# A fused state-space, attention and routed feed-forward block: summing the two products of every second chunk on GpSimd, and moving scratch and evictions

## What was changed

In chunks 1, 3, 5 and 7 GpSimd adds `w2` to `w1` and TensorE multiplies only the sum, so these chunks have 32 matmuls and not 64. All GpSimd products have 512 elements. A matmul still has 32 moving columns, but a chunk's output is spread over a whole bank with a stride. ScalarE keeps two of the four copies per chunk, and VectorE takes the other two. The first half's mean, square, variance and scale are placed elsewhere among the chunks. In the first projection the low weights are used ahead of the low x. In the second norm, mean, variance and Newton scratch lie in PSUM, and ScalarE writes the normed rows from a scale and an offset.

```diff
+POOL_SUMS = (1, 3, 5, 7)
@@ def out_at(k):
-        return banks[:, OUT_BANK[k % 2], 0:SC * CB * NA // 2]
+        return banks[:, OUT_BANK[k % 2], :].rearrange("p (q r x) -> p q r x", q=SC // 2, r=2)
+    def leaving(k, odd_s, odd_a):
+        src = out_at(k)[odd_s * NB:(odd_s + 1) * NB, :, 0, :].rearrange("p q (c a e) -> p q c a e", c=CB, e=2)[:, :, :, :, odd_a]
+        dst = M.H[odd_a * NB:(odd_a + 1) * NB, :, :, chunk(k)].rearrange("p a c (q e) -> p q c a e", e=2)[:, :, :, :, odd_s]
+        return dst, src
@@ GpSimd
-                for c in range(CB):
-                    ins = ptt(out=w[k % NW][:, :, c, :], in0=spread(G[:, c, chunk(k)], 2, NA),
-                              in1=E[:, :, chunk(k)].rearrange("p a s -> p s a"), op=ALU.mult)
+                ins = ptt(out=w[k % NW][:, :, :, :], in0=spread(G[:, :, chunk(k)].rearrange("p c s -> p s c"), 3, NA),
+                          in1=spread(E[:, :, chunk(k)].rearrange("p a s -> p s a"), 2, CB), op=ALU.mult)
+            if k in POOL_SUMS:
+                link(ins)
+                ins = ptt(out=w1[k % NW][:, :, :, :], in0=w1[k % NW][:, :, :, :], in1=w2[k % NW][:, :, :, :], op=ALU.add)
@@ VectorE
+        def leave_odd(k):
+            dve.wait_ge(filled, k + 1)
+            for odd_a in range(2):
+                ins = nc.vector.tensor_copy(*leaving(k, 1, odd_a))
+            ins.then_inc(freed_odd, 1)
@@
-            if k == NCH // 2 + 1:
+            if k == NCH - 2:
                 mean_off(0)
-        scale(0)
+            if k == NCH - 1:
+                scale(0)
+            if k:
+                leave_odd(k - 1)
+        leave_odd(NCH - 1)
@@ ScalarE
-            for odd_s in range(2):
-                for odd_a in range(2):
...
-                    ins = nc.scalar.copy(dst, src)
+            for odd_a in range(2):
+                ins = nc.scalar.copy(*leaving(k, 0, odd_a))
@@
-            if k == NCH - 2:
-                square(0)
...
+            if k == NCH - 3:
+                square(0)
+            if k == NCH - 2:
                 nc.scalar.activation(M.spare[:, :], M.phase[:, 0:1], ACT.Sqrt)
-        root(0)
+                root(0)
@@ TensorE
                 pe.wait_ge(freed, k - 1)
+                pe.wait_ge(freed_odd, k - 1)
...
-                for n, w in enumerate((w1, w2)):
+                sources = (w1,) if k in POOL_SUMS else (w1, w2)
+                for n, w in enumerate(sources):
@@
-            if k == NCH - 2:
+            if k == NCH - 3:
                 pe.wait_ge(squared, 1)
                 average(M.sq, 0, var_at, varied)
@@ the projections
-                    h, d, part = int(name[3]), m % DK, m // DK
+                    h, d, part = int(name[3]), m % DK, ((0, 2, 1) if name == "VA.0" else (0, 1, 2))[m // DK]
...
-        pe.wait_ge(M.freed, NCH - 1)
         project("VA.0", 0, DK)
@@ the second norm
+    mv = banks[:, T_BANK[0], 0:2 * CB].rearrange("p (c k) -> p c k", c=CB)
+    nwt = banks[:, T_BANK[0], 2 * CB:3 * CB]
+        def norm(c):
+            act.wait_ge(newton, 5 * c + 5)
+            nc.scalar.activation(xn[:, c, :], h2[:, c, :], ACT.Identity, scale=rec[:, c:c + 1], bias=off[:, c:c + 1]).then_inc(xn_ready, 1)
@@
-            stt(n, r, -0.5, r, ALU.mult, ALU.mult).then_inc(newton, 1)
-            stt(n, var, LN_EPS, n, ALU.add, ALU.mult).then_inc(newton, 1)
-            stt(r, n, 1.5, r, ALU.add, ALU.mult).then_inc(newton, 1)
-            ts(xn[:, c, :], h2[:, c, :], mv[:, c, 0:1], r, ALU.subtract, ALU.mult).then_inc(xn_ready, 1)
+            stt(n, var, LN_EPS, r, ALU.add, ALU.mult).then_inc(newton, 1)
+            stt(n, n, -0.5, r, ALU.mult, ALU.mult).then_inc(newton, 1)
+            stt(rec[:, c:c + 1], n, 1.5, r, ALU.add, ALU.mult).then_inc(newton, 1)
+            ts(off[:, c:c + 1], mv[:, c, 0:1], rec[:, c:c + 1], -1.0, ALU.mult, ALU.mult).then_inc(newton, 1)
```

More of the change, by code:

```diff
@@ L235, in s4d_and_norm @@
     parts, v_ready = sem("w_parts"), sem("v_ready")
-    filled, freed = sem("filled"), sem("freed")
+    filled, freed, freed_odd = sem("filled"), sem("freed"), sem("freed_odd")
     averaged, centred, squared, varied = sem("ln_averaged"), sem("ln_centred"), sem("ln_squared"), sem("ln_varied")
@@ L570, in leave @@
             act.wait_ge(filled, k + 1)
-            got = out_at(k).rearrange("p (q x) -> p q x", x=CB * NA)
-            for odd_s in range(2):
-                for odd_a in range(2):
[L574 to L577, removed]
-                    ins = nc.scalar.copy(dst, src)
+            for odd_a in range(2):
+                ins = nc.scalar.copy(*leaving(k, 0, odd_a))
             ins.then_inc(freed, 1)
@@ L621, in _ @@
                 sines(k + AHEAD)
-            if k == NCH - AHEAD - 1:
+            if k == NCH - 3:
+                square(0)
+            if k == NCH - 2:
                 nc.scalar.activation(M.spare[:, :], M.phase[:, 0:1], ACT.Sqrt)
-        root(0)
+                root(0)
         leave(NCH - 1)
@@ L658, in _ @@
                 pe.wait_ge(freed, k - 1)
+                pe.wait_ge(freed_odd, k - 1)
             for q in range(SC // 2):
-                at = out_at(k)[:, q * CB * NA:(q + 1) * CB * NA]
-                for n, w in enumerate((w1, w2)):
+                sources = (w1,) if k in POOL_SUMS else (w1, w2)
+                for n, w in enumerate(sources):
                     for e in range(2):
-                        ins = nc.tensor.matmul(at[e * NB:(e + 1) * NB, :],
-                                               V[k % NV][:, :, 2 * q + e], w[k % NW][:, 2 * q + e, :, :].rearrange("p c a -> p (c a)"),
-                                               start=(n == 0), stop=(n == 1), tile_position=(0, e * NB))
+                        cols_w = w[k % NW][:, 2 * q + e, :, :].rearrange("p c a -> p (c a)")
+                        ins = nc.tensor.matmul(out_at(k)[e * NB:(e + 1) * NB, q, 0, :], V[k % NV][:, :, 2 * q + e], cols_w,
+                                               start=(n == 0), stop=(n == len(sources) - 1), tile_position=(0, e * NB))
             ins.then_inc(filled, 1)
@@ L672, in _ @@
                 pe.wait_ge(freed, NCH // 2)
+                pe.wait_ge(freed_odd, NCH // 2)
                 average(M.H, 0, mean_at, averaged)
-            if k == NCH - 2:
+            if k == NCH - 3:
                 pe.wait_ge(squared, 1)
@@ L679, in last_average @@
             pe.wait_ge(freed, NCH)
+            pe.wait_ge(freed_odd, NCH)
             average(M.H, 1, mean_at, averaged)
@@ L693, in turn_h @@
                         ins.then_inc(turned, 1)
-        M.freed, M.last_average, M.last_variance, M.turn_h = freed, last_average, last_variance, turn_h
+        M.last_average, M.last_variance, M.turn_h = last_average, last_variance, turn_h
 def attention_and_ffn(nc, block, M, S, banks, weights, la_gate, lora_bt, base_b, out_b, out):
@@ L723, in attention_and_ffn @@
     h2 = M.h2
-    st, mv = R("ff_bn", [P, CB, 2, 6]), R("ff_mean_var", [P, CB, 2])
-    dev, rec, nwt = R("ff_deviation", [P, CB + 1]), R("ff_reciprocal", [P, CB]), R("ff_newton", [P, CB])
+    st, off = R("ff_bn", [P, CB, 2, 6]), R("ff_offset", [P, CB])
+    dev, first, rec = R("ff_deviation", [P, CB + 1]), R("ff_first_reciprocal", [P, CB]), R("ff_reciprocal", [P, CB])
     tri, lg, m8 = R("ff_earlier", [P, NE, NE]), R("ff_logits", [P, CB, NE]), R("ff_sorted", [P, CB, 8])
@@ L1171, in _ @@
         root(0)
+        norm(0)
         leave_normed(0)
@@ L1174, in _ @@
         root(1)
+        norm(1)
         weight_high(nc, act, M, S, 19)
@@ L1265, in normalise @@
             nc.vector.bn_aggr(out=mv[:, c, :], in_=st[:, c, :, :]).then_inc(bn, 1)
-            r, n, var = rec[:, c:c + 1], nwt[:, c:c + 1], mv[:, c, 1:2]
+            r, n, var = first[:, c:c + 1], nwt[:, c:c + 1], mv[:, c, 1:2]
             dve.wait_ge(rooted, c + 1)
             nc.vector.reciprocal(r, dev[:, c:c + 1]).then_inc(newton, 1)
-            dve.wait_ge(newton, 4 * c + 1)
-            stt(n, r, -0.5, r, ALU.mult, ALU.mult).then_inc(newton, 1)
-            dve.wait_ge(newton, 4 * c + 2)
-            stt(n, var, LN_EPS, n, ALU.add, ALU.mult).then_inc(newton, 1)
-            dve.wait_ge(newton, 4 * c + 3)
-            stt(r, n, 1.5, r, ALU.add, ALU.mult).then_inc(newton, 1)
-            dve.wait_ge(newton, 4 * c + 4)
-            ts(xn[:, c, :], h2[:, c, :], mv[:, c, 0:1], r, ALU.subtract, ALU.mult).then_inc(xn_ready, 1)
+            dve.wait_ge(newton, 5 * c + 1)
+            stt(n, var, LN_EPS, r, ALU.add, ALU.mult).then_inc(newton, 1)
+            dve.wait_ge(newton, 5 * c + 2)
+            stt(n, n, -0.5, r, ALU.mult, ALU.mult).then_inc(newton, 1)
+            dve.wait_ge(newton, 5 * c + 3)
+            stt(rec[:, c:c + 1], n, 1.5, r, ALU.add, ALU.mult).then_inc(newton, 1)
+            dve.wait_ge(newton, 5 * c + 4)
+            ts(off[:, c:c + 1], mv[:, c, 0:1], rec[:, c:c + 1], -1.0, ALU.mult, ALU.mult).then_inc(newton, 1)
         def normed_low(c):
```

## The computation

```python
# h: (16 batch, 128 channels as tokens, 1024 positions), computed from x per channel and 64 modes n
dtA = A * exp(log_dt);  Cc = x * B * (exp(dtA) - 1) / A            # complex
h = 2 * real(einsum('chn,hnl->chl', Cc, exp(dtA[:, :, None] * arange(1024))))
h = h + attention(layernorm(h))      # 32 heads, ALiBi, causal, w_qkv (3072, 1024), w_out (1024, 1024)
h = h + ffn(layernorm(h))            # base matmul 1024x1024, plus top 2 of 8 LoRA experts of rank 16
```

## The kernel as it stood

| | |
|---|---|
| time, median of 3 (lowest to highest) | 241.58 us (240.42 to 242.01) |
| the profiled execution: its time / span of its slowest core | 240.81 / 239.1 us |
| spans of all cores | 231.3 to 239.1 us |
| TensorE busy | 202.8 us (85%) |
| VectorE / ScalarE / GpSimd busy | 147.6 / 144.6 / 135.5 us |
| one chunk product of 256 elements (GpSimd, mean) | 803 ns |
| one eviction copy of 64x128 (ScalarE, mean) | 386 ns |
| one multiply by the decay, 128x1024 (VectorE, mean) | 1222 ns |

### Profiler output for the unedited kernel

The page is one execution under the profiler, slowest core; times in us unless marked ns, Lnnn a source line. Parts: engine busy times, 40 slices in busy tenths (PEclk is TensorE's granted clock), DMA queues, the critical chain, the costliest instruction groups (busy, mean ns, idle before and its releaser), DMA issues.

```text
span 239.1 us, 4653 instructions; the slowest of 8 cores (231.3 to 239.1 us)
## 1 busy us (share of the span) xinstructions
PE 202.8 (85%) x1711; PEld 174.2 (73%) x1711; DVE 147.6 (62%) x441; ACT 144.6 (60%) x347; POOL 135.5 (57%) x128
## 2 busy tenths in 40 slices
PE   0005853999999999999899799999999999969995
PEld 0002313799999898899679699999976788858895
DVE  4999999437242659501562577767758164998612
ACT  2499979489952649324927787778949805704000
POOL 2000009968993075998950699656897980882000
PEclk9999977785576799999999999999999999979999
DMA  6950004000082000546008957036049008100202
GB/s 138 315 177 0 0 0 175 3 0 3 4 263 90 0 3 0 173 121 236 1 3 252 329 164 312 1 99 256 3 152 379 5 0 300 51 3 0 88 3 88
DMA packets 4630, 25.05 MB, mean 105 GB/s; under 512 B 640, under 2 KB 1024, under 8 KB 2048
## 3 DMA queue, kind: packets, MB, share of 16 engines
q1 hardware_dynamic: 4608, 24.76, 30.1%
HBM read 23.71 MB, written 1.05 MB: 104 GB/s over the span
## 4 chain that ended last, share of the span: by engine, by line
PE 63%; DMA 8%; DVE 6%; ACT 5%; issue 3%; POOL 2%; SPq 0%; ACTq 0%; DVEq 0%; POOLq 0%
PE banks L894 20%; PE banks L665 12%; DMA w_raw<-weights 8%; PE banks L998 7%; PE banks L958 6%; PE banks L649 5%; ACT at_scores L1105 3%; PE banks L643 3%; PE banks L922 2%; POOL s_w L341 2%; PE banks L940 1%; PE banks L913 1%; DVE ff_normed L1277 1%; PE banks L1015 1%; PE banks L930 1%
## 5 line engine op out<-in xcount | busy, mean ns | idle before, releaser
L166 POOL TENSOR_TENSOR w_low<-w_raw,w_high 128x512 fp32r<-128x512 f32 x68 | 90.9, 1378 | 42.1 <-ACT w_high L158 42.1
L341 POOL TENSOR_TENSOR s_w<-s_g,s_e 128x256 f32<-128x256 f32 x32 | 24.5, 803 | 36.8 <-ACT s_e L553 33.2
L158 ACT CAST w_high<-w_raw 128x2048 fp32r<-128x2048 f32 x20 | 37.7, 1902 | 6.1 <-DMA w_raw<-weights 6.0
L665 PEld LDWEIGHTS banks<-s_w,s_v 128*64 128x64 f32 x512 | 29.3, 207 | 8.0 <-issue 8.0
L665 PE MATMUL banks<-s_w,s_v 128*64 128x32 f32 x512 | 29.8, 290 | 5.3 <-POOL s_w L341 5.3
L894 PE MATMUL banks<-x_high,w_low 128*128 128x256 f32 x128 | 33.0, 294 | 0.0
L894 PE MATMUL banks<-x_high,w_high 128*128 128x256 f32 x128 | 31.4, 282 | 0.0
L1105 ACT ACTIVATE at_scores<-at_scores,at_minima 128x128 f32<-128x128 f32 x64 | 24.8, 389 | 3.5 <-DVE at_minima L1202 3.5
L637 PE MATMUL banks<-mean_w 128*128 128x512 f32 x14 | 8.2, 752 | 20.8 <-DVE s_e L439 20.8
L894 PEld LDWEIGHTS banks<-x_high,w_low 128*128 128x128 f32 x128 | 24.3, 190 | 1.4 <-issue 1.2
L894 PEld LDWEIGHTS banks<-x_high,w_high 128*128 128x128 f32 x128 | 24.4, 191 | 0.1
(11 more groups left out here) (200 smaller groups left out, 435.7 us busy)
## 6 DMA issues: line engine op xcount, KB each, us to landing
w_raw<-weights SPq DMA_DIRECT2D x20, 1024.0 KB, 8.0
out<-ff_result SPq DMA_DIRECT2D x3, 256.0 KB, 2.1
ff_lora_a_gate<-la_gate SPq DMA_DIRECT2D x1, 544.0 KB, 9.6
at_out_b<-out_b SPq DMA_DIRECT2D x1, 512.0 KB, 4.4
ff_base_b<-base_b SPq DMA_DIRECT2D x1, 512.0 KB, 5.3
ff_lora_b<-lora_bt SPq DMA_DIRECT2D x1, 512.0 KB, 10.7
s_pack<-pack SPq DMA_DIRECT2D x1, 448.0 KB, 5.0
out<-ff_result SPq DMA_DIRECT2D x2, 128.0 KB, 1.7
```

The costliest lines, as they stand in the source:

```text
L158: nc.scalar.copy(M.high[k][:, :], M.raw[k][:, :]).then_inc(S.w_high, 1)
L166: ins = nc.gpsimd.tensor_tensor(out=M.low[k][:, piece], in0=M.raw[k][:, piece], in1=M.high[k][:, piece].bitcast(F32), op=ALU.subtract)
L341: ins = ptt(out=w[k % NW][:, :, c, :], in0=spread(G[:, c, chunk(k)], 2, NA), in1=E[:, :, chunk(k)].rearrange("p a s -> p s a"), op=ALU.mult)
L665: ins = nc.tensor.matmul(at[e * NB:(e + 1) * NB, :], V[k % NV][:, :, 2 * q + e], w[k % NW][:, 2 * q + e, :, :].rearrange("p c a -> p (c a) ...
```

## A guess before measuring

The prediction took TensorE's matmuls to bound the kernel in the chunks, where the change acts first. From 241.6 us it took 7 us for the chunks and 2 us for the second norm, giving 232.6 us, range 229.0 to 238.0 us.

## On the chip

| | before | changed |
|---|---|---|
| time, median (lowest to highest) | 241.15 us (240.42 to 242.01) | 234.16 us (231.89 to 235.64) |
| span of the slowest core in the profiled execution | 239.1 us | 232.2 us |
| spans of all cores, median | 235.6 us | 228.0 us |
| TensorE busy / matmuls | 202.8 us / 1711 | 194.9 us / 1583 |
| VectorE / ScalarE / GpSimd busy | 147.6 / 144.6 / 135.5 us | 151.1 / 140.3 / 139.1 us |

The account below looks back on a forecast made before the run.

Parts of the forecast that it names:

- Chunks bound by TensorE; 7 us less: In the chunks, half the matmuls of four chunks go, 4 x 1.85 = 7.4 us; chunks end about 7 us sooner.
- The start: At the start of the chunks, the first pair is ready earlier, gaining perhaps 1 us.
- a risk of a 1.5 us wait: After chunk 5, the squares' average may wait some 1.5 us for mean and square.
- GpSimd keeps up: In the chunks, GpSimd has 26 us of work from 36 us on and ends near 62 to 65 us, ahead of TensorE.
- The evictions: In the chunks, VectorE's load rises about 0.8 us a chunk to some 3.2, ScalarE's falls as much; neither exceeds TensorE's former time.
- The second norm, 2 us: Between 202 and 213 us, PSUM steps and a ScalarE copy close nearly all of TensorE's 2.2 us idle time: 2 us.
- The strong way to the other side: First projections, 80 to 104 us: clock stays near 0.67, about 10 us more; with 3 us chunk stalls, near 245 us.

## Review

### Why the prediction came out as it did

**The main cause.** The kernel is 7.0 us faster (234.16 against 241.15 us) because TensorE has 128 chunk matmuls fewer, where it was busy without a gap. With the sums taken out of the changed kernel, and all else left, it took 240.74 us: 6.6 of the 7.0 us are gone. But the sums are not enough. Alone in the kernel before they gave 238.72 us, a third of the gain. Most of the rest comes through with the new places of the first norm's average and scale: with those alone put back, the changed kernel took 237.52 us, 3.4 us more. The parts are not additive; each needs the other. With sums, shared copies and new places together the kernel before took 236.14 us, 5.0 us less than beside it. The last 2 us are not assigned by any run: longer products, the strided output, the order in the first projection and the second norm (0.4 us by the traces, below) are left, and scatter (the ratio's interval is 0.968 to 0.988).

**Chunks bound by TensorE; 7 us less.** The forecast was that half the matmuls of four chunks, 7.4 us of TensorE's time, come off the path. Right in size: TensorE's chunk matmuls took 7.4 us less, and the first projection starts 8.3 us earlier in the trace. The forecast priced the matmuls "at the clock of this stage, 0.67", and that condition does not hold. A chunk matmul takes 57 ns at a granted clock of 0.50, the 1.2 GHz level, and 54 ns at 1.00, the 2.4 GHz level, so the saving does not hang on the clock. The Trainium skill, "TensorE: Matmul & The Clock Gate", section "Wait — 56ns, not 53.3ns?", says that TensorE's sequencer runs at one rate whatever the array's clock, and that with hardware decoding off it needs about 62 ns per matmul, which bounds short ones. The trace agrees that the price is the same at either level; its 54 to 57 ns lie below the 62, and there the measurement decides. No run here shows which limit it is. The start was to gain perhaps 1 us and gained 0.2.

**What the forecast left out there.** It took the new places of the averages only as a risk of a 1.5 us wait. That wait was 0.5 us. It did not see that the shorter chunks make the norm's chain (average of the squares, root, scale) the last thing before the projection unless it is moved up. With the old places TensorE waited 1.5 us for `V` of chunk 6 (counted from 0) and 1.7 us for the scaled rows, and the squares' average took 3.8 us in place of 2.05, at half the clock. So the sum had the right total, with a condition that it did not name. In the changed kernel this average ran at a granted clock of 1.00, and that gave 1.7 us that the forecast had not counted.

**GpSimd keeps up.** Right. Forecast: 26 us of work, end at 62 to 65 us. (Its own terms, 1.25 us for a product or a sum, add up to 25 us.) Measured: 28.2 us, end at 64.1 us. The sums took 1.28 us each, close to the 1.25 forecast. The products of 512 elements took 1.62 us on average in the first two chunks and 1.37 us behind them, and not 1.25. Whether the longer products matter stays open: with them cut in two the first projection started 1.5 us later in the trace, but the time, 235.80 us, was within the scatter.

**The evictions.** VectorE's copies took 0.8 us a chunk, as forecast. Shared evictions without the new places brought nothing that can be told apart (ratio 0.987 beside 0.989). With them, taking the sharing back cost 1.4 us (235.55 us), which is not clear of the scatter.

**The second norm, 2 us.** This is the step that failed. TensorE idled 2.2 us before the second sequence's rows, and the forecast was: "small steps in PSUM and a copy of about 1.1 us on ScalarE should close nearly all of this gap". TensorE's gap of 2.2 us before the transpose did close. The norm's last part, from reciprocal to written rows, fell from 6.1 us (old norm in the changed kernel) to 2.3. But putting the old norm back cost only 0.2 us by the medians, which is not told apart from none. The next thing in line took the gain over: TensorE now waits 1.7 us for the gates of the first sequence, and they wait on VectorE behind the low part of the last weights, whose high part ScalarE makes after the norm. The forecast removed one wait and did not ask what the next matmul behind it waits for. How much is left shows best in the traces: from TensorE's first transpose of normed rows to the feed-forward's last 24 matmuls of 512 columns it is 22.5 us with the new norm (four of five traces; 22.7 in the fifth) and 22.95 us with the old (three traces), so 0.4 us.

**The strong way to the other side.** The risk named was that gaps between shorter chunks keep the clock low through the first projections. It did not come: between 80 and 104 us the granted clock was 1.00. But the clock did cost something later. On the slowest core a dip to 0.76 between 114 and 120 us, after TensorE had stood idle for 1.9 us while ScalarE made the first exponentials, cost 1.5 us in the first matmuls behind it (3.3 against 1.85 us for eight). The weight load ahead of that dip, on the chain both times, landed after 10.6 us where it had been 10.0. So the lead of 7.6 us at the end of the first projections was 5.5 us at the start of the output projection. By those last 24 matmuls of the feed-forward it was 6.9 us again: 0.4 us from the norm, and 1.0 us because the kernel before had a clock dip of its own there (0.55 between 212.2 and 216.0 us; 24 matmuls in 6.50 us where the next 24 of that size took 5.44).

**The sum.** 241.6 - 7 - 2 = 232.6 us was forecast and 234.16 us measured. The 2 us for the norm were worth 0.4. That the rest comes to 7 us is in part luck: of the 8.3 us at the first projection, 1.7 came from an average at the high clock that the forecast had not counted, and 2.8 were gone again at the output projection.

### What to carry to other kernels

Work taken off the engine that bounds a stage is paid out only as far as the next chain allows: list what the first instruction behind the stage waits for, and move that chain up together with the cut. A gap before one matmul is worth what lies between it and the wait of the next; here 2.2 us of idle time were worth 0.4. Undo each part in the whole and also try it alone: the two numbers (6.6 and 2.3 us for the sums) tell of a partner that neither shows by itself. And a lead early in the kernel is not yet a gain: with sums, shared copies and new places alone, 9.3 us at the first projection were 3.3 us at the output projection in the trace, and 5.0 us in the time.

### What the runs showed of the hardware

- Chunk matmuls of 32 moving fp32 columns with 64 columns of weights cost 54 to 59 ns each at either clock, while an average's matmul (128 columns, 16 in a row) cost 3.73 / 16 = 233 ns at 0.50 and 2.05 / 16 = 128 ns at 1.00.
- A VectorE step on one element per partition with both inputs in SBUF took 1.22 us while GpSimd was subtracting in pieces of 1.25 us (kernel before); with one of its inputs in PSUM it took 0.18 us under the same GpSimd work, and with both in SBUF and GpSimd idle 0.16 us (first sequence's norm, before). The Trainium skill, "SBUF — State Buffer", section "SBUF: two separate sides", has VectorE with two SBUF inputs and a GpSimd read exclude each other for a whole instruction. The traces agree: 1.22 us is nearly the length of one such GpSimd instruction.
- The same low part of a weight unit (128x2048) took VectorE 2.3 us with the old norm, and 3.6 us in the changed kernel, where it met two additions of GpSimd.
- Behind TensorE's idle time the granted clock fell in some traces and not in others. After 1.9 us of idle time in two pieces it fell to 0.76 between 114 and 120 us, and eight matmuls took 3.3 us in place of 1.85; after a gap of 2.2 us it fell to 0.55 in the kernel before and, after one of 2.1 us, stayed at 1.00 in the changed kernel with the old norm (slowest core each time).
